# Decoder kernel on one core: the self attention and the cross attention share an identity and two buffers, and the first x and context of the cross attention are fetched before its phase begins

## The chip, the cores and the metric

The kernel runs on one core of one Trainium2 chip. The metric is the time of one execution in microseconds (us) on the device. An x of 16 batches of 256 tokens with 512 channels and a context of the same shape go in, a tensor like x comes out. All times below are from one core, since there is only one.

## What is computed

Two decoder layers, each with a self attention, a cross attention to the context and a feed-forward part, each on the layer norm of x and added to x:

```python
x = x + _L0_attn_ref(_layernorm(x), ...)              # 16 heads of 64, rotary, causal
x = x + _L0_xattn_ref(_layernorm(x), ctx, ctx, ...)   # 16 heads of 32, causal, no biases
x = x + _L0_ffn_ref(_layernorm(x), ...)               # 32 experts
x = x + _L1_attn_ref(_layernorm(x), ...)              # attention by normed q and k
x = x + _L1_xattn_ref(_layernorm(x), ctx, ctx, ...)
x = x + _L1_ffn_ref(_layernorm(x), ...)               # one FP8 linear
```

The change is in the first two of these. The cross attention is

```python
Q = _split_heads(query @ Wq.T); K = _split_heads(key @ Wk.T); V = _split_heads(value @ Wv.T)
attn = softmax(Q K / sqrt(32) + causal)
out = concat(attn @ V) @ Wo.T
```

## The kernel before, in words

**Phases.** `decoder` (L2218) runs five phases one after the other: `self0`, `cross0`, `experts`, `norm1` and `last`. Each opens a `Phase` (L37) that owns its SBUF tiles, its PSUM banks and its semaphores. When a phase ends, `Phase.clear` (L51) has GpSimd (POOL in the profile) clear and free the semaphores and then makes all engines meet at a barrier, so nothing of the next phase is issued before everything of this one is done. The output of a phase goes through DRAM: `self0` writes x1, which `cross0` reads.

**One phase.** `attention_phase` (L217) is the code of both `self0` (with `rotary` true) and `cross0` (false). The work of the 16 batches is a software pipeline: `over_batches` (L86) calls a body for r = -1, 0, a loop of 1 to 14, and then r = 15 and 16, where r = -1 starts batch 0 up. What each engine does in a body is a list written by hand in `ORDERS` (L167), a string of steps for each engine; a `+` behind a step means that it belongs to the next batch. All waits are on semaphores, and each engine works through its list strictly in order.

**What a phase needs before its first product.** The identity matrix (for transposes on TensorE, PE in the profile), x of batch 0, the weights, and for `cross0` the context of batch 0. SyncE (SP) issues all of these DMAs on one queue. The weights are float32 and are used as pairs of high and low parts: ScalarE (ACT) makes the high part (`high_pieces`, L609), VectorE (DVE) the difference (`low_pieces`, L708). The pieces of `cross0` are Wq, Wk, Wv and Wo, 1 MB each, in a staging tile `w_stage`. x goes through the layer norm on DVE (`norm_stats` L715, `apply_norm` L726, one power on POOL, L394), through the transposes on PE (`transposes_in`, L459), and then also into a high part on ACT (`high_parts`, L616) and a low part on DVE (`low_parts`, L734). The context, already transposed in DRAM, goes from `c_t` into `cTh` on ACT (`context_hi`, L621) and `cTl` on DVE (`context_lo`, L740).

**The order at the start of `cross0`.** SP: x of batch 0, identity, Wq, Wk, context, Wv, mask, Wo (L351 to L371). ACT: `high_pieces(1)` (L672, Wq), then from the body for r = -1 the steps C0, C1, X0, X1, and behind X1 the other pieces (L693). DVE: norm of batch 0, `low_pieces(1)` (L814, Wq), C0, C1, X0, X1, then Wk, Wv, Wo, then the key copies of Q0 and Q1 (`keys`, L761). PE: transposes, then Q0 (queries from x, keys from the context, `q_and_k` L497), Q1, and the first scores S0 (`scores`, L524).

**The end of `self0`.** Its buffer `x_t` is last read by the transposes of batch 15. Its buffer `raw` [128, 2, 2, 256] holds q and k before the rotation (`before_rotation` L628 writes it, `rotation` L745 reads it and counts `rot_mul`). `res` is the residual; the last store of x1 (L383) waits for the last output product.

## Time and profile before

| | us |
|---|---|
| median of 3 runs | 3495.65 (3493.59 to 3501.51) |
| the profiled execution's own time | 3496.94 |
| its span, first to last instruction | 3495.0 |
| `self0`, from 0 to the first DMA of `cross0` | 1096.32 |
| `cross0`, to the first DMA of `experts` | 637 |

The profiled execution was 1.94 us longer than its span. Busy shares over the span are PE 89%, weight loads of PE 66%, DVE 60%, ACT 40% and POOL 38%; the DMA engines moved 456.14 MB, a mean of 131 GB/s. In a timeline a row gives the start, the duration, the engine (SPq is the queue of SP), the line of the kernel, and what was written from what; what stands in brackets is how long the engine had been idle and which instruction or DMA released it. A DMA row of SP shows how long the issue took, not the transfer.

### The profile page before, as it was taken

How to read it: one execution, taken by the hardware profiler on the slowest of the kernel's cores; microseconds unless marked ns; L12 is line 12 of the kernel's file. 1: busy time of each engine (PE TensorE's matmuls, PEld its weight loads, DVE VectorE, ACT ScalarE, POOL GpSimd, SP SyncE). 2: the span in 40 equal slices, each digit the busy share in tenths (PEclk: the TensorE clock that was granted, in tenths of full speed). 3: DMA queues.
4: the chain of work that ended last, by engine and by line, in shares of the span. 5: the costliest groups of instructions: out<-in, count | busy, mean ns of one | idle time of the engine just before them, and what ended most of it. 6: DMA issues, size and time to landing. Idle time of an engine off the chain costs nothing. (4 is left out here: it accounts for less than half of the span.)

```text
span 3495.0 us, 72193 instructions
## 1 busy us (share of the span) xinstructions
PE 3095.4 (89%) x23768; PEld 2317.1 (66%) x23768; DVE 2081.2 (60%) x5225; ACT 1395.8 (40%) x4587; POOL 1324.8 (38%) x1995
## 2 busy tenths in 40 slices
PE   6999999999996999999758777777689996999997
PEld 5888888888885787787534333333367774676764
DVE  6666666766664878878652111111166676888886
ACT  4444444444433555555331111111011114777774
POOL 2554544544542444444310000000022224888886
PEclk9999999999997999999869889888899998999999
DMA  3001001001002121121269999999821113222221
GB/s 130 19 18 36 18 18 36 18 18 36 18 13 98 37 72 48 48 72 48 79 262 385 426 426 425 425 425 426 330 91 66 66 56 110 71 84 74 79 80 34
DMA packets 151161, 456.14 MB, mean 131 GB/s; under 512 B 13332, under 2 KB 65816, under 8 KB 130616
## 3 DMA queue, kind: packets, MB, share of 16 engines
q1 hardware_dynamic: 130104, 434.33, 32.1%
q10 hardware_dynamic: 20992, 20.98, 1.7%
q8 instruction: 36, 0.59, 0.1%
q14 instruction: 29, 0.24, 0.0%
HBM read 399.69 MB, written 55.57 MB: 130 GB/s over the span
## 5 line engine op out<-in xcount | busy, mean ns | idle before, releaser
L413 POOL TENSOR_TENSOR cross_prob<-cross_prob,cross_rsum 128x128 f32<-128x128 f32 (+1 forms) x512 | 255.5, 528 | 349.6 <-DVE cross_rsum L797 349.2
L413 POOL TENSOR_TENSOR self_prob<-self_prob,self_rsum 128x128 f32<-128x128 f32 (+1 forms) x512 | 285.4, 583 | 245.2 <-DVE self_rsum L797 245.1
L1791 POOL TENSOR_TENSOR last_prob<-last_prob,last_rsum 128x256 f32<-128x256 f32 x512 | 303.9, 624 | 112.9 <-DVE last_rsum L2127 110.7
L654 ACT ACTIVATE self_prob<-self_S,self_neg_max 128x128 f32<-128x128 f32 (+1 forms) x512 | 211.7, 425 | 199.9 <-DVE self_neg_max L789 199.8
L407 POOL TENSOR_TENSOR self_QK_T<-self_QK_T,self_turned 128x512 f32<-128x512 f32 x128 | 164.4, 1284 | 294.4 <-DVE self_QK_T L752 292.6
L1225 PE MATMUL experts_H<-moe_w,experts_tok 128*32 128x512 f32 x1024 | 165.1, 803 | 121.5 <-DMA moe_b<-in_L_ffn_w 110.2
L1448 POOL MEMSET norm_minus_half<- 128x2 f32 x1 | 0.1, 99 | 692.3 <-POOLq L53 692.3
L2006 ACT ACTIVATE last_prob<-last_S,last_neg_max 128x256 f32<-128x256 f32 x512 | 237.5, 488 | 41.4 <-DVE last_neg_max L2123 41.4
L654 ACT ACTIVATE cross_prob<-cross_S,cross_neg_max 128x128 f32<-128x128 f32 (+1 forms) x512 | 209.9, 428 | 76.0 <-DVE cross_neg_max L789 75.1
L1342 DVE COPY experts_hidT<-experts_T 128x512 f32<-128x512 f32 x32 | 22.1, 692 | 327.7 <-PE experts_T L1236 327.7
L1225 PEld LDWEIGHTS experts_H<-moe_w,experts_tok 128*32 128x32 f32 x1024 | 40.5, 141 | 225.9 <-issue 168.4
L2123 DVE TENSOR_REDUCE last_neg_max<-last_S 128x2 f32<-128x512 f32 x256 | 167.4, 681 | 23.3 <-PE last_S L1917 22.6
L1937 PE MATMUL last_T<-last_ident,last_prob 128*128 128x128 f32 x1024 | 167.1, 287 | 15.5 <-DVE last_probT L2132 12.7
L809 DVE SCALAR_TENSOR_TENSOR self_zTl<-self_Z,self_bv_c,self_zTh 128x256 fp32r<-128x256 f32 x128 | 61.3, 479 | 179.7 <-ACT self_zTh L670 179.7
L1937 PEld LDWEIGHTS last_T<-last_ident,last_prob 128*128 128x128 f32 x1024 | 116.0, 144 | 74.7 <-issue 44.5
L73 PE MATMUL self_A<-self_xTh,self_wqh 128*128 128x256 f32 x512 | 151.4, 296 | 15.7 <-DVE self_V L759 10.9
L1243 PE MATMUL experts_O<-moe_w,experts_hidT 128*32 128x512 f32 x1024 | 122.4, 620 | 40.0 <-DMA moe_w<-in_L_ffn_w 35.8
L789 DVE TENSOR_REDUCE self_neg_max<-self_S 128x1 f32<-128x128 f32 (+1 forms) x512 | 153.9, 348 | 4.8 <-issue 4.2
L789 DVE TENSOR_REDUCE cross_neg_max<-cross_S 128x1 f32<-128x128 f32 (+1 forms) x512 | 153.4, 350 | 1.1
L558 PE MATMUL cross_T<-cross_ident,cross_prob 128*128 128x128 f32 x768 | 133.0, 282 | 17.5 <-ACT cross_probT L661 11.2
L73 PE MATMUL self_A<-self_xTh,self_wkh 128*128 128x256 f32 x512 | 148.0, 289 | 0.0
L670 ACT ACTIVATE self_zTh<-self_Z,self_bv_c 128x256 fp32r<-128x256 f32 x128 | 60.8, 475 | 212.8 <-PE self_Z L575 212.8
(314 smaller groups left out, 9827.0 us busy)
## 6 DMA issues: line engine op xcount, KB each, us to landing
moe_w<-in_L_ffn_w SPq DMA_DIRECT2D x64, 4096.0 KB, 37.0
self_x_t<-in_x SPq DMA_DIRECT2D x16, 512.0 KB, 3.6
self_res<-in_x SPq DMA_DIRECT2D x16, 512.0 KB, 3.5
x<-self_res SPq DMA_DIRECT2D x16, 512.0 KB, 2.8
cross_x_t<-x SPq DMA_DIRECT2D x16, 512.0 KB
cross_c_t<-in_ctx SPq DMA_DIRECT2D x16, 512.0 KB, 6.2
cross_res<-x SPq DMA_DIRECT2D x16, 512.0 KB, 3.6
x<-cross_res SPq DMA_DIRECT2D x16, 512.0 KB, 2.8
```

Source lines behind the costliest of these rows:

```text
L73: pe.matmul(out, ah, bh, start=first, stop=False)
L407: pool.tensor_tensor(to, to, turned.rearrange("p a s -> p (a s)"), ALU.add).then_inc(rot_ok, 1)
L413: ins = pool.tensor_tensor(pr, pr, rsum[:, h, t:t + 1].to_broadcast([P, KQ[t]]), ALU.mult)
L558: mm = pe.transpose(TP[:, o:o + P], prob[:, h % NP, SOFF[t] + k * P:SOFF[t] + (k + 1) * P], ident[:, :])
L654: ins = act.activation(prob[:, h % NP, SOFF[t]:SOFF[t] + KQ[t]], SC[h % G][:, SOFF[t]:SOFF[t] + KQ[t]], ACT.Exp, bias=neg_max[:, h, t:t + ...
L789: ins = dve.tensor_reduce(neg_max[:, h, t:t + 1], SC[h % G][:, SOFF[t]:SOFF[t] + KQ[t]], AX.X, ALU.max, negate=True)
L1225: pe.matmul(HP[s][32 * n:32 * n + 32, :], tok[:, s, k, :], w1_s[s][:, k, n * 512:(n + 1) * 512], start=(k == 0), stop=False, tile_position ...
L1243: mm = pe.matmul(OP[s][32 * n:32 * n + 32, :], hidT[:, s, q, 32 * n:32 * n + 32], w2_s[s][:, n, q, :], start=(q == 0), stop=(q == NQ - 1), ...
L1791: ins = pool.tensor_tensor(pr, pr, rsum[:, h, t:t + 1].to_broadcast([P, S]), ALU.mult)
L1937: mm = pe.transpose(TP[:, o:o + P], prob[:, h % NP, t * S + k * P:t * S + (k + 1) * P], ident[:, :])
L2006: ins = act.activation(prob[:, h % NP, t * S:(t + 1) * S], SC[h % G][:, t * S:(t + 1) * S], ACT.Exp, bias=neg_max[:, h, t:t + 1], scale=1. ...
L2123: dve.tensor_reduce(neg_max[:, h, :], SC[h % G][:, :].rearrange("p (t k) -> p t k", t=T), AX.X, ALU.max, negate=True).then_inc(max_ok, 1)
```

## The change

A new class `Handover` holds three SBUF tiles and three semaphores that live through both phases: `ident`, `x_t` (the x buffer), and `spare`, which is `raw` in the self attention and `c_t` in the cross attention (the same 4 KB of each partition under two shapes). `decoder` opens it around the two phases.

```diff
+class Handover:
+    def __init__(self, nc, ctx, x_next, c_next):
+        self.x_next, self.c_next = x_next, c_next
+        self.ident = ctx.enter_context(nc.sbuf_tensor("front_ident", [P, P], F32))
+        self.x_t = ctx.enter_context(nc.sbuf_tensor("front_x_t", [P, T, D], F32))
+        self.spare = ctx.enter_context(nc.sbuf_tensor("front_spare", [P, 2, 2, S], F32))
+        self.ident_in, self.x_first, self.c_first = (nc.alloc_semaphore(name=f"front_{n}") for n in ("ident_in", "x_first", "c_first"))
...
-        ident = ph.sb("ident", [P, P])
-        x_t = ph.sb("x_t", [P, T, D])
+        ident, x_t, ident_in = over.ident, over.x_t, over.ident_in
+        if not rotary:
+            ph.sems += [over.ident_in, over.x_first, over.c_first]
...
-            raw = ph.sb("raw", [P, 2, 2, S])
+            raw = over.spare
...
-            c_t = ph.sb("c_t", [P, KD, S])
+            c_t = over.spare.rearrange("p a b s -> p (a b) s")
```

On SP, the cross attention no longer loads x, identity and context at its start. It waits for the two early transfers, which were issued in the body for the last batch of the self attention, and passes them on by incrementing its own semaphores:

```diff
-            sp.dma_start(x_t[:, :, :], x_in[0].rearrange("(t p) d -> p t d", p=P)).then_inc(x_ok, 16)
-            sp.dma_start(ident[:, :], consts["ident"]).then_inc(ident_in, 16)
+            if rotary:
+                sp.dma_start(x_t[:, :, :], x_in[0].rearrange("(t p) d -> p t d", p=P)).then_inc(x_ok, 16)
+                sp.dma_start(ident[:, :], consts["ident"]).then_inc(ident_in, 16)
             load_piece(0)
             load_piece(1)
             if not rotary:
-                sp.dma_start(c_t[:, :, :], ctxT[0].rearrange("(k p) s -> p k s", p=P)).then_inc(c_ok, 16)
+                sp.wait_ge(over.x_first, 16)
+                sp.sem_inc(x_ok, 16)
+                sp.wait_ge(over.c_first, 16)
+                sp.sem_inc(c_ok, 16)
             load_piece(2)
...
                     sp.dma_start(res[:, :, :], x_in[r].rearrange("(t p) d -> p t d", p=P)).then_inc(res_in, 16)
+                if rotary and isinstance(r, int) and r == n_batch - 1:
+                    sp.wait_ge(a_full, uses.at(("X", 1), r) + 1)
+                    sp.dma_start(x_t[:, :, :], over.x_next).then_inc(over.x_first, 16)
+                    sp.wait_ge(rot_mul, n_batch * 2 * NG)
+                    sp.dma_start(over.spare[:, :, :, :].rearrange("p a b s -> p (a b) s"), over.c_next).then_inc(over.c_first, 16)
```

On ACT the high part of Wq moves behind the two context steps, on DVE the low part of Wq likewise:

```diff
-            high_pieces(1)
+            if rotary:
+                high_pieces(1)
...
                         context_hi(key, n)
+                        if is_before(r) and key == ("C", 1):
+                            high_pieces(1)
...
-            low_pieces(1)
+            if rotary:
+                low_pieces(1)
...
                         context_lo(key, n)
+                        if is_before(r) and key == ("C", 1):
+                            low_pieces(1)
```

**How instructions move on SP**, from the last batch of the self attention to the last weight of the cross attention (`x<-self_res` is the store of x1, `w_stage` holds the cross attention's weights). Before:

```order
L383 DMA x<-self_res 128x2x512
L386 DMA self_res<-in_x 128x2x512
L383 DMA x<-self_res 128x2x512
...
L351 DMA cross_x_t<-x 128x2x512
L352 DMA cross_ident<-in_ident 128x128
L349 DMA cross_w_stage<-in_L_xattn_Wq 128x4x512
L349 DMA cross_w_stage<-in_L_xattn_Wk 128x4x512
L356 DMA cross_c_t<-in_ctx 128x4x256
L349 DMA cross_w_stage<-in_L_xattn_Wv 128x4x512
L359 DMA cross_mask_b<-in_mask_b 128x128
L349 DMA cross_w_stage<-in_L_xattn_Wo 128x4x512
```

Now:

```order
L400 DMA x<-self_res 128x2x512
L403 DMA self_res<-in_x 128x2x512
L407 DMA front_x_t<-x 128x2x512
L409 DMA front_spare<-in_ctx 128x4x256
L400 DMA x<-self_res 128x2x512
...
L361 DMA cross_w_stage<-in_L_xattn_Wq 128x4x512
L361 DMA cross_w_stage<-in_L_xattn_Wk 128x4x512
L361 DMA cross_w_stage<-in_L_xattn_Wv 128x4x512
L376 DMA cross_mask_b<-in_mask_b 128x128
L361 DMA cross_w_stage<-in_L_xattn_Wo 128x4x512
```

Three DMAs are gone from the start of the cross attention, two of them stand now between the last load of the residual and the last store of the self attention, and the identity is loaded once.

**On DVE**, at the start of the cross attention (`h` and `l` at the end of a name are the high and low part). Before:

```order
L729 TENSOR_SCALAR cross_x_t<-cross_x_t,cross_mv,cross_rstd 128x512 x2
L713 TENSOR_TENSOR cross_wql<-cross_w_stage,cross_wqh 128x2048
L743 TENSOR_TENSOR cross_cTl<-cross_c_t,cross_cTh 128x512 x2
L737 TENSOR_TENSOR cross_xTl<-cross_A,cross_xTh 128x512 x2
L713 TENSOR_TENSOR cross_wkl<-cross_w_stage,cross_wkh 128x2048
L713 TENSOR_TENSOR cross_wvl<-cross_w_stage,cross_wvh 128x2048
L713 TENSOR_TENSOR cross_wol<-cross_w_stage,cross_woh 128x2048
L766 COPY cross_QK_T<-cross_A 128x256
```

Now:

```order
L755 TENSOR_SCALAR front_x_t<-front_x_t,cross_mv,cross_rstd 128x512 x2
L769 TENSOR_TENSOR cross_cTl<-front_spare,cross_cTh 128x512 x2
L739 TENSOR_TENSOR cross_wql<-cross_w_stage,cross_wqh 128x2048
L763 TENSOR_TENSOR cross_xTl<-cross_A,cross_xTh 128x512 x2
L739 TENSOR_TENSOR cross_wkl<-cross_w_stage,cross_wkh 128x2048
L739 TENSOR_TENSOR cross_wvl<-cross_w_stage,cross_wvh 128x2048
L739 TENSOR_TENSOR cross_wol<-cross_w_stage,cross_woh 128x2048
L792 COPY cross_QK_T<-cross_A 128x256
```

The low part of the context stands ahead of that of Wq; the norm, the low parts of x and the other weights keep their places. ACT's order changes in the same way, the context's high part ahead of that of Wq. On PE and POOL the order is the same as before.

## Rows read from the trace of the kernel before

**Rows 1.** the page's part 1, the busiest engine: busy us, share, instructions
```profile
PE 3095.4 (89%) x23768; PEld 2317.1 (66%) x23768; DVE 2081.2 (60%) x5225; ACT 1395.8 (40%) x4587; POOL 1324.8 (38%) x1995
```

**Rows 2.** windows: us, busy time (count) of each engine, PEclk, DMA share, GB/s
```profile
1096.32:1112.91 16.59, 1.94 (x9) 1.57 (x9) 7.48 (x13) 5.12 (x6) 0.80 (x2) 0.52 0.93 323
...
1112.91:1121.06 8.15, 8.00 (x49) 7.57 (x49) 7.03 (x4) 4.69 (x4) 0.00 (x0) 0.73 0.55 193
```

**Rows 3.** timeline of SP: start us, us, queue, line, DMA; around the phase change
```profile
1092.46 0.39 SPq L383 DMA_DIRECT2D x<-self_res  x1
...
1096.32 0.37 SPq L351 DMA_DIRECT2D cross_x_t<-x  x1
...
1096.74 0.46 SPq L352 DMA_DIRECT2D cross_ident<-in_ident  x1
...
1097.25 0.43 SPq L349 DMA_DIRECT2D cross_w_stage<-in_L_xattn_Wq  x1
...
1098.27 0.52 SPq L356 DMA_DIRECT2D cross_c_t<-in_ctx  x1
...
1099.87 4.34 SPq L359 DMA_DIRECT2D cross_mask_b<-in_mask_b  x1
...
1104.25 0.44 SPq L349 DMA_DIRECT2D cross_w_stage<-in_L_xattn_Wo  x1
```

**Rows 4.** timeline of DVE, PE, ACT, 1100 to 1113 us; [idle before <- releaser]
```profile
1100.04 1.29 DVE L718 BATCH_NORM_STATS2 cross_stats<-cross_x_t 128x6 f32<-128x512 f32 x2 [7.61 <-DMA cross_x_t<-x]
...
1102.70 1.00 DVE L729 TENSOR_SCALAR cross_x_t<-cross_x_t,cross_mv,cross_rstd 128x512 f32<-128x512 f32 x2 [0.89 <-POOL cross_rstd L394]
...
1103.85 1.94 PE L465 MATMUL cross_A<-cross_ident,cross_x_t 128*128 128x128 f32 x8 [12.24 <-DVE cross_x_t L729]
...
1104.78 1.91 ACT L614 ACTIVATE cross_wqh<-cross_w_stage 128x2048 fp32r<-128x2048 f32 x1 [27.37 <-DMA cross_w_stage<-in_L_xattn_Wq]
...
1106.73 2.29 DVE L713 TENSOR_TENSOR cross_wql<-cross_w_stage,cross_wqh 128x2048 fp32r<-128x2048 f32 x1 [3.02 <-ACT cross_wqh L614]
...
1109.70 1.15 ACT L626 ACTIVATE cross_cTh<-cross_c_t 128x512 fp32r<-128x512 f32 x2 [3.00 <-DMA cross_c_t<-in_ctx]
...
1110.36 1.29 DVE L743 TENSOR_TENSOR cross_cTl<-cross_c_t,cross_cTh 128x512 fp32r<-128x512 f32 x2 [1.34 <-ACT cross_cTh L626]
...
1110.75 1.06 ACT L619 ACTIVATE cross_xTh<-cross_A 128x512 fp32r<-128x512 f32 x2
...
1111.57 1.28 DVE L737 TENSOR_TENSOR cross_xTl<-cross_A,cross_xTh 128x512 fp32r<-128x512 f32 x2
...
1112.91 0.58 PE L73 MATMUL cross_A<-cross_xTh,cross_wqh 128*128 128x256 f32 x1 [7.12 <-DVE cross_xTl L737]
```

**Rows 5.** the same timeline, 1111 to 1122 us
```profile
1111.71 1.91 ACT L614 ACTIVATE cross_wkh<-cross_w_stage 128x2048 fp32r<-128x2048 f32 x1
...
1118.06 2.29 DVE L713 TENSOR_TENSOR cross_wol<-cross_w_stage,cross_woh 128x2048 fp32r<-128x2048 f32 x1
...
1120.26 0.42 DVE L766 COPY cross_QK_T<-cross_A 128x256 f32<-128x256 f32 x1
...
1121.06 0.94 PE L536 MATMUL cross_S<-cross_QK_T 32*128 32x128 f32 x16
```

**Rows 6.** DMA issues, 13 to 25 us: KB each, us from issue to landing
```profile
self_V<-in_L_attn_W_Q SPq DMA_DIRECT2D x1, 1024.0 KB, 5.7
...
self_V<-in_L_attn_W_V SPq DMA_DIRECT2D x1, 1024.0 KB, 4.9
```

**Rows 7.** windows, columns as in rows 2, while the cross attention's weights arrive
```profile
1104.00:1112.00 8.00, 1.79 (x8) 1.38 (x7) 3.93 (x4) 4.21 (x6) 0.00 (x0) 0.50 1.04 381
```

**Rows 8.** timeline of DVE and SP in the last batch of the self attention
```profile
1035.39 0.89 DVE L752 TENSOR_TENSOR self_QK_T<-self_raw,self_cosT 128x512 f32<-128x512 f32 x1
...
1053.41 0.38 SPq L386 DMA_DIRECT2D self_res<-in_x  x1
```

**Rows 9.** windows, columns as in rows 2, the 15 us behind the first scores
```profile
1121.06:1136.00 14.94, 12.88 (x101) 11.03 (x101) 11.85 (x41) 8.24 (x36) 5.56 (x11) 0.89 0.00 1
```

More of the change, by code:

```diff
@@ L214 @@
 }
+class Handover:
[5 more added lines that the diff above has]
+        self.ident_in, self.x_first, self.c_first = (nc.alloc_semaphore(name=f"front_{n}") for n in ("ident_in", "x_first", "c_first"))
 def attention_phase(nc, name, n_batch, x_in, x_out, consts, wq, wk, wv, wo, d_head, causal, order,
-                    ctxT=None, bq=None, bk=None, bv=None, bo=None, rope=None):
+                    over, ctxT=None, bq=None, bk=None, bv=None, bo=None, rope=None):
     rotary = rope is not None
@@ L307, in attention_phase @@
             bo_r = ph.sb("bo_r", [P, D])
-        ident_in = ph.sem("ident_in")
         const_in = ph.sem("const_in")
@@ L2220, in scratch @@
         return nc.dram_tensor(name, shape, F32, kind="Internal").ap()
+    x1, x2, x4 = (scratch(f"x{i}", (n_batch, S, D)) for i in (1, 2, 4))
+    front = ExitStack()
+    over = Handover(nc, front, x1[0].rearrange("(t p) d -> p t d", p=P), a["ctx_1024"][0].rearrange("(k p) s -> p k s", p=P))
     def self0(x, y):
         attention_phase(nc, "self0", n_batch, x, y, c, a["L0_attn_W_Q"], a["L0_attn_W_K"], a["L0_attn_W_V"], a["L0_attn_W_O"],
-                        64, True, "self", bq=a["L0_attn_b_Q"], bk=a["L0_attn_b_K"], bv=a["L0_attn_b_V"], bo=a["L0_attn_b_O"],
+                        64, True, "self", over, bq=a["L0_attn_b_Q"], bk=a["L0_attn_b_K"], bv=a["L0_attn_b_V"], bo=a["L0_attn_b_O"],
                         rope=(c["cosT"], c["sinT"]))
@@ L2227, in cross0 @@
         attention_phase(nc, "cross0", n_batch, x, y, c, a["L0_xattn_Wq"], a["L0_xattn_Wk"], a["L0_xattn_Wv"], a["L0_xattn_Wo"],
-                        32, True, "cross0", ctxT=a["ctx_1024"])
+                        32, True, "cross0", over, ctxT=a["ctx_1024"])
     E, HID = a["L0_ffn_w1"].shape[0], a["L0_ffn_w1"].shape[2]
@@ L2247, in last @@
                    a["L1_xattn_bv"], a["L1_xattn_bo"], a["L1_ffn_bias"], "last")
-    x1, x2, x4 = (scratch(f"x{i}", (n_batch, S, D)) for i in (1, 2, 4))
-    self0(a["x"], x1)
-    cross0(x1, x2)
+    with front:
+        self0(a["x"], x1)
+        cross0(x1, x2)
     experts(x2)
```

## The prediction

> **What bounds the kernel now.** I read the page first: PE is busy for 3095 of 3495 us [rows 1], so over the run PE sets the pace, and a change that leaves its work alone can only fill PE's idle time. The change touches none of PE's 23768 products; it moves DMAs and two conversions at one place, the passage from `self0` to `cross0`. So the second view is the windows of that passage: from the first DMA of `cross0` at 1096.32 to the first product at 1112.91 are 16.59 us in which PE works 1.94 us [rows 2]. This is all that the change can reach. What I add up is therefore when the product Q0 starts, counted from that first DMA, which I call T0.
>
> The third view is the timeline of the stretch. SP issues x, identity, Wq, Wk, context, Wv in this order [rows 3]. Then two lines of work run [rows 4]. The line of x: x is there at T0 + 3.72 (1100.04), the norm ends at T0 + 7.38, the transposes run from T0 + 7.53 to 9.47. The line of Wq and the context: ACT gets Wq at T0 + 8.46 (1104.78), DVE makes the low part from 10.41 to 12.70, and ACT waits 3.00 us more for the context, at T0 + 13.38. Only then come the context's parts and, behind them on both engines, the parts of x that were ready since 9.47; the low ones start at T0 + 15.25, and PE starts 1.34 us later, at T0 + 16.59. The last wait to end is thus the context's DMA, and before it Wq's. With the context early, Wq's is left.
>
> **The change, part by part.**
>
> *The DMAs taken away from the start.* 0.5 MB of x, 64 KB of identity and 0.5 MB of context leave the queue, and Wq is its first transfer. No row shows such a transfer first in this place, so I bound it. From below: a 1 MB weight of the self attention took 4.9 us from issue to landing, another 5.7 [rows 6]. From above: Wq took 7.53 us here from its issue (1097.25) to its use, with x and identity in front. My value: the first 0.5 MB will come as x did, in 3.72 us, and the second at the 381 GB/s of the following stretch [rows 7], 0.524 / 0.381 = 1.38 us; together **5.1 us**. It lies near the lower rows, and I stay with it because those had, as Wq now has, a queue with little in front of them.
>
> The page "DMA: Bandwidth & Descriptors" of the Trainium skill, section Bandwidth, measured 6.15 us for a transfer of 1 MB. The two rows of this trace lie below that; by the page's figure Wq would be 1.05 us later than in my sum and the gain as much smaller.
>
> *The hand-over on SP.* x counts as there when SP has issued Wq and Wk, about T0 + 1.1 (1097.25 to 1098.27 is 1.02 us for these two issues). The norm takes 3.66 us as before (1100.04 to 1103.70), so it ends at T0 + 4.8, and the transposes at 6.9. The context's high part runs from about T0 + 1.2 to 2.4 on ACT, its low part from 4.8 to 6.1 on DVE, both inside the wait for Wq: cost nothing, as long as Wq is later than T0 + 4.2 or so.
>
> *The line that remains.* Wq's high part from T0 + 5.1 to 7.0 (1.91 us), the low part from 7.05 (1.95 us behind, as 1104.78 to 1106.73), x's low parts 2.20 us later (the pace of two such steps, 1118.06 to 1120.26 [rows 5]), at T0 + 9.25; x's high parts run on ACT from 7.0 to 8.1 and are in time. PE starts 1.34 us later, at **T0 + 10.6** instead of 16.59: **6.0 us** earlier. With Wq at 4.9 it is 6.2, with Wq at 7.53 it is 3.6.
>
> *What is late next.* Q0 and Q1 take PE 8.15 us [rows 2], so S0 comes at T0 + 18.7. It needs the key copy of Q0, which stands on DVE behind the low parts of Wk, Wv and Wo. At 381 GB/s each further weight comes 2.75 us after the last: Wk at 7.9, Wv at 10.6, Wo at 13.4 (Wk's conversion, at 1111.71 before [rows 5], follows x's high parts at 8.1). Then ACT converts Wo from 13.4 to 15.3, DVE from 15.35 to 17.55, and the copy (0.42 us) ends at about T0 + 18.0, 0.7 us ahead of S0. Before, it ended at 1120.68 with S0 at 1121.06 [rows 5]. So this doesn't take the gain back, but a Wo that comes over 0.7 us later would. The issue of the mask, which held SP for 4.34 us behind six transfers [rows 3], has three 1 MB transfers in front now, and the issue of Wo moves forward.
>
> *The DMAs added to the end of `self0`.* SP is at that place at 1053.8, behind the load of the residual (issued at 1053.41). Both conditions hold by then: the last rotation ended at 1036.28 [rows 8], and the transposes of batch 15 ran in the body before. So neither wait holds SP, nothing is queued behind them but the last store, issued at 1092.46, 39 us later, and 1 MB takes 5 to 6 us [rows 6]. I cost them at nothing. If that cover were gone, the store would be later by as much, and T0 with it.
>
> *The rest.* Sharing the tiles adds no instruction; one DMA and its 64 KB are saved, three semaphores stay longer. The extra increments on SP cost less than an issue (0.4 us) and delay only Wv, which has 10 us. Zero.
>
> *PE's clock.* PE's first run of products had a mean granted clock of 0.73 [rows 2]: of its 8.15 us 4.4 were at 1.2 GHz, the rest at 2.4. Wholly at 2.4 GHz it would take 5.95 us (2.2 less), wholly at 1.2 GHz 11.9 (3.75 more). I take it as unchanged: PE is idle for 9.7 us ahead of the transposes instead of 12.24 [rows 4], after which the clock was at 1.2 GHz already.
>
> **Sum:** 6.0 us less. Against the profiled execution's own 3496.94 that is 3490.9; that execution was 1.3 us above the median of 3495.65, so the forecast for the median is **3489.7**. A measurement of this kernel can tell 0.2%, 7.0 us, from no change. The forecast is 0.17%: real by the trace, but inside that band.
>
> **The rivals.**
>
> *A, as above,* gain 4.6 to 7.0 us: 3488.7 to 3491.0, likeliest 3489.7. Chance 0.50. For it: both waits that end last hang on bytes that leave the queue.
>
> *B, Wq comes late all the same.* The first bytes of the phase might be slow whatever they are, and Wk, right behind, might share the engines with Wq. With Wq at 7.53 the gain is 3.6, the time 3492.1. For it: 323 GB/s over the whole stretch against 381 in its later part [rows 2, 7]. Against it: rows 6. Chance 0.11.
>
> *C, the clock of the first batch plays along.* In the 15 us behind S0 the mean granted clock is 0.89 [rows 9]: about 3.3 us at 1.2 GHz in the midst of work, which cost some 1.7 us. When the steps of this first batch stand otherwise to each other, since DVE has its weights done earlier, such a piece can vanish: 6.0 + 1.7 = 7.7 us, 3488.0. Chance 0.30, with what a spread of the runs of 8 us (3493.59 to 3501.51) adds on this side.
>
> The page "TensorE: Matmul & The Clock Gate" of the Trainium skill, Part 1, says that the number of products in the slow clock varies from run to run of the same kernel. By that C may come in one run and not in the next; one trace can't show this.
>
> *D, nothing comes of it.* The start of `cross0` is only shifted into a wait further on, in its first batch. Time 3495.6. Against it: PE is busy for 12.9 of the 14.9 us there [rows 9], so the others follow it, and its idle time is too short to swallow 6 us. Chance 0.05.
>
> *E, slower.* The other side of C: with the transposes earlier and then a second pause, PE might stay at 1.2 GHz from Q0 to 1136, the end of rows 9. Of its busy time in there 3.75 us (8.15 less 4.4) and 9.6 us (12.88 less 3.3) were at 2.4 GHz, and each of these would take one more: 13.3 more, less the 6.0 that is 7.3 us slower, 3503. It decides from 6.0 us of such work done at the low clock in addition, and is seen as slower by 0.2% from 13.0. Against it: the clock rose within Q0 and Q1 after a longer pause. Chance 0.04.
>
> **How the numbers follow.** Faster by over 0.2% is C, 0.30; slower E, 0.04; within 0.2% A, B and D, 0.66. The predicted time is A's, 3489.7. The range takes in A, B and C with 1 to 3 us of the spread of medians on each side, 3485 to 3494; D and E lie outside.
>
> **What would show it.** In the changed profile: (1) the first DMA of `cross0` within 0.5 us of 1096.3; (2) the early fetches issued near 1054 and landed before 1062; (3) Wq's conversion on ACT 5.1 us after T0 (B: 7.5); (4) the first product Q0 at T0 + 10.6 and S0 at T0 + 18.7; (5) `cross0` from its first DMA to that of `experts` 6 us shorter than 637, with the same length of the steady batches; (6) all later phases as long as before. The prediction is wrong if Q0 starts later than T0 + 12, if DVE's key copy and not PE's work precedes S0, or if the gain at S0 isn't found at the end of `cross0`.

## The result, and the profile after

| us | before | changed |
|---|---|---|
| median of 20 runs each | 3494.94 (3486.39 to 3501.51) | **3488.47** (3483.91 to 3494.54) |
| the profiled execution's own time | 3496.94 | 3487.01 |
| its span | 3495.0 | 3485.0 |
| T0, the first DMA of `cross0` | 1096.32 | 1098.38 |
| `cross0`, T0 to the first DMA of `experts` | 637.35 | 630.61 |

The ratio is 0.9982, with a 95% interval of 0.9976 to 0.9988: 6.3 us less (4.2 to 8.4). That is within 0.2% of the time before, and forecast were 6.0 us less and 3489.7; the interval excludes that nothing changed, but it is too wide to tell a gain of 4.7 us from one of 6.0.

**The work is the same.** The busiest engine of the changed kernel's page answers to [rows 1]: PE has 3090.1 us where it had 3095.4 (16 of its matmuls left no record in this trace), DVE and POOL are within 1.4 us of before.

```profile
PE 3090.1 (89%) x23752; PEld 2316.5 (66%) x23768; DVE 2080.6 (60%) x5225; ACT 1398.2 (40%) x4587; POOL 1326.2 (38%) x1995
```

**The passage.** The windows from T0 to the first product and from there to the first scores, to be read against [rows 2]:

```profile
1098.38:1109.68 11.30, 1.94 (x8) 1.57 (x9) 7.45 (x14) 5.90 (x7) 0.80 (x2) 0.50 0.91 320
1109.68:1118.07 8.39, 8.39 (x49) 8.26 (x49) 6.97 (x4) 4.14 (x3) 0.00 (x0) 0.66 0.74 263
```

The stretch in which PE had 1.94 us of work is 11.30 us long instead of 16.59; PE, DVE and POOL are busy in it as long as before (ACT has one step of the next weight more), so what went is waiting. Q0 and Q1 take 8.39 us where it was 8.15, all of it products without a gap. The timeline of SP shows the queue, against [rows 3, 8]:

```profile
1056.60 0.38 SPq L403 DMA_DIRECT2D self_res<-in_x  x1
1057.02 0.47 SPq L407 DMA_DIRECT2D front_x_t<-x  x1
1057.53 0.47 SPq L409 DMA_DIRECT2D front_spare<-in_ctx  x1
1094.55 0.39 SPq L400 DMA_DIRECT2D x<-self_res  x1
1098.38 0.37 SPq L361 DMA_DIRECT2D cross_w_stage<-in_L_xattn_Wq  x1
...
1099.91 0.89 SPq L376 DMA_DIRECT2D cross_mask_b<-in_mask_b  x1
1100.84 0.52 SPq L361 DMA_DIRECT2D cross_w_stage<-in_L_xattn_Wo  x1
```

The two early fetches follow the residual without a pause, 37 us ahead of the store. From store to T0 it is 3.83 us, as before (1092.46 to 1096.32, 3.86). The mask's issue, which held SP for 4.34 us, takes 0.89. Now the two lines of work, in the timeline of ACT, DVE and PE, against [rows 4]:

```profile
1099.38 1.29 DVE L744 BATCH_NORM_STATS2 cross_stats<-front_x_t 128x6 f32<-128x512 f32 x2 [4.87 <-SPq L371]
1099.45 1.15 ACT L649 ACTIVATE cross_cTh<-front_spare 128x512 fp32r<-128x512 f32 x2 [19.32 <-SPq L373]
...
1102.96 1.29 DVE L769 TENSOR_TENSOR cross_cTl<-front_spare,cross_cTh 128x512 fp32r<-128x512 f32 x2
1103.20 1.94 PE L488 MATMUL cross_A<-front_ident,front_x_t 128*128 128x128 f32 x8 [9.51 <-DVE front_x_t L755]
1104.19 1.91 ACT L637 ACTIVATE cross_wqh<-cross_w_stage 128x2048 fp32r<-128x2048 f32 x1 [3.59 <-DMA cross_w_stage<-in_L_xattn_Wq]
1106.13 2.29 DVE L739 TENSOR_TENSOR cross_wql<-cross_w_stage,cross_wqh 128x2048 fp32r<-128x2048 f32 x1 [1.88 <-ACT cross_wqh L637]
1108.34 1.28 DVE L763 TENSOR_TENSOR cross_xTl<-cross_A,cross_xTh 128x512 fp32r<-128x512 f32 x2
1109.68 0.58 PE L73 MATMUL cross_A<-cross_xTh,cross_wqh 128*128 128x256 f32 x1 [4.55 <-DVE cross_xTl L763]
```

The releasers in the brackets tell the story. x and context are released by an increment of SP (L371, L373) and no longer by a DMA; the only DMA that an engine waits for is Wq's, for which ACT waits 3.59 us with the context's high part already made. From there the chain has no gap: high part, low part 1.94 us behind, x's low parts 2.21 later, PE 1.34 later. In the rows after that the other weights arrive at the forecast's pace, 2.7 to 2.8 us each, but all as late as Wq was (Wv at T0 + 11.23 instead of 10.6, Wo at 14.07 instead of 13.4), against [rows 5]:

```profile
1109.61 1.91 ACT L637 ACTIVATE cross_wvh<-cross_w_stage 128x2048 fp32r<-128x2048 f32 x1 [0.74 <-DMA cross_w_stage<-in_L_xattn_Wv]
1112.45 1.91 ACT L637 ACTIVATE cross_woh<-cross_w_stage 128x2048 fp32r<-128x2048 f32 x1 [0.92 <-DMA cross_w_stage<-in_L_xattn_Wo]
1114.39 2.29 DVE L739 TENSOR_TENSOR cross_wol<-cross_w_stage,cross_woh 128x2048 fp32r<-128x2048 f32 x1 [0.36 <-ACT cross_woh L637]
1116.60 0.42 DVE L792 COPY cross_QK_T<-cross_A 128x256 f32<-128x256 f32 x1
1118.07 0.94 PE L559 MATMUL cross_S<-cross_QK_T 32*128 32x128 f32 x16
```

ACT waits 0.74 and 0.92 us for Wv and Wo; the key copy ends at 1117.02, 1.05 us ahead of S0, so PE's products and not DVE set S0. The landing of the same transfers, in the DMA issues from 1095 to 1125 us (KB each, us from issue to landing), against [rows 6]:

```profile
cross_w_stage<-in_L_xattn_Wq SPq DMA_DIRECT2D x1, 1024.0 KB, 5.8
cross_w_stage<-in_L_xattn_Wk SPq DMA_DIRECT2D x1, 1024.0 KB, 8.0
cross_w_stage<-in_L_xattn_Wv SPq DMA_DIRECT2D x1, 1024.0 KB, 10.1
cross_w_stage<-in_L_xattn_Wo SPq DMA_DIRECT2D x1, 1024.0 KB, 11.6
```

Wq took 5.8 us. "DMA: Bandwidth & Descriptors" of the Trainium skill, section Bandwidth, measured 6.15 us for 1 MB, as the busy time of the DMA engines for a load issued from GpSimd; this trace, from the issue on SP to the landing, is 0.35 us below it, and above the 5.1 us that the forecast was built on.

**Where the time went between the two first profiles.** The spans differ by 10.0 us, more than the runs do. The differences by stage, from the start times of the DMAs that open them: T0 2.06 later; `cross0` 6.74 shorter; the routing behind it 0.43, `experts` 1.15, `norm1` 2.84 and `last` 0.90 shorter. The change touches only the first two, so more executions of both kernels were needed to tell what is its own.

### The profile page after: what moved, and what is told of

It is laid out like the page before. It is cut to its first block and busy times, and to the rows that moved or that the text cites. A ratio compares the mean times of both kernels' runs of the same rounds, so it can differ in the third digit from the quotient of the medians.

```text
span 3485.0 us, 72178 instructions
## 1 busy us (share of the span) xinstructions
PE 3090.1 (89%) x23752; PEld 2316.5 (66%) x23768; DVE 2080.6 (60%) x5225; ACT 1398.2 (40%) x4587; POOL 1326.2 (38%) x1995
## 5 line engine op out<-in xcount | busy, mean ns | idle before, releaser
L1966 PE MATMUL last_T<-last_ident,last_prob 128*128 128x128 f32 x1024 | 166.8, 287 | 15.4 <-DVE last_probT L2161 12.7
L581 PE MATMUL cross_T<-front_ident,cross_prob 128*128 128x128 f32 x768 | 132.7, 282 | 17.6 <-ACT cross_probT L684 11.3
```

Source lines behind the costliest of these rows:

```text
L581: mm = pe.transpose(TP[:, o:o + P], prob[:, h % NP, SOFF[t] + k * P:SOFF[t] + (k + 1) * P], ident[:, :])
L1966: mm = pe.transpose(TP[:, o:o + P], prob[:, h % NP, t * S + k * P:t * S + (k + 1) * P], ident[:, :])
```

## The experiments

Every stage below is read in the same way in each trace: Wq is the start of its high part on ACT, Q0 and S0 are PE's first product and first scores, "first store" is the first store of `cross0`'s output, all counted from that trace's T0.

| trace | T0 | Wq | Q0 | S0 | first store | S0 to it | `cross0` | span |
|---|---|---|---|---|---|---|---|---|
| before | 1096.32 | 8.46 | 16.59 | 24.74 | 91.16 | 66.42 | 637.35 | 3495.0 |
| b3_before_trace | 1095.54 | 7.76 | 15.32 | 23.82 | 90.43 | 66.61 | 634.90 | 3486.5 |
| b4_before_trace | 1094.81 | 8.84 | 16.23 | 24.43 | 90.92 | 66.49 | 636.87 | 3489.6 |
| changed | 1098.38 | 5.81 | 11.30 | 19.69 | 86.30 | 66.61 | 630.61 | 3485.0 |
| a1_again | 1098.41 | 5.90 | 11.39 | 19.82 | 86.44 | 66.62 | 630.88 | 3492.7 |
| c2_after | 1098.51 | 5.77 | 11.25 | 19.73 | 86.36 | 66.63 | 632.69 | 3496.8 |
| a2_old_order | 1094.75 | 5.77 | 12.46 | 20.17 | 86.71 | 66.54 | 631.28 | 3486.0 |
| a3_only_x | 1096.74 | 5.77 | 13.14 | 20.99 | 86.05 | 65.06 | 630.81 | 3484.2 |
| a4_only_c | 1096.90 | 6.90 | 12.39 | 20.50 | 87.15 | 66.65 | 633.25 | 3488.7 |
| b1_reload | 1098.29 | 8.75 | 16.30 | 24.26 | 89.29 | 65.03 | 633.45 | 3488.2 |
| b2_weights_early | 1091.86 | 1.02 | 8.21 | 16.12 | 82.78 | 66.66 | 628.40 | 3485.1 |
| c1_converted | 1098.70 | | 7.06 | 14.25 | 79.01 | 64.76 | 620.70 | 3479.5 |
| d1_pitch | 1098.41 | 5.73 | 11.22 | 19.67 | 86.29 | 66.62 | 630.79 | 3493.6 |
| d2_place | 1095.51 | 5.77 | 11.25 | 18.60 | 83.63 | 65.03 | 629.88 | 3484.1 |

**a1_again: the changed kernel once more.** No edit.

> The changed kernel a second time, for the others of this chip to be compared with. If the gain is the passage alone: product Q0 starts 11.3 us after the first DMA of the cross attention, the cross attention is 6.7 us shorter than before (630.6 against 637.35), and the self attention's 2.2 us more of the first profile (all lost between 30 and 90 us at a granted clock of 0.77 and 0.94) come or go by chance. If the early fetches or the new places of the tiles cost the self attention something, its 1098.4 comes again. Time 6 us below before.

Measured: 3487.86 against 3494.33, ratio 0.9986 (0.9977 to 0.9994). The passage is the same to 0.1 us, and so is T0, 1098.41.

**a2_old_order: both fetches early, but Wq converted ahead of the context on ACT and DVE, as before.**

```diff
-            if rotary:
-                high_pieces(1)
+            high_pieces(1)
...
-                        if is_before(r) and key == ("C", 1):
-                            high_pieces(1)
```

(and the same for `low_pieces`).

> Both early fetches kept, but Wq converted ahead of the context again. Theory (the line Wq, low part of Wq, low part of x sets Q0): the two context parts, 1.20 us from start to start on DVE, come back between Wq's low part and x's, so Q0 starts at T0 + 12.5 instead of 11.3 and about 1.2 us of the gain go. Rival (PE or the key copy bounds what follows): Q0 later by 1.2 us, S0 as in the changed kernel.

Measured: 3490.68, ratio 0.9988 (0.9979 to 0.9997). Q0 starts at T0 + 12.46, 1.16 us later than in the changed kernel. The timeline of ACT and DVE shows where:

```profile
1100.52 1.91 ACT L637 ACTIVATE cross_wqh<-cross_w_stage 128x2048 fp32r<-128x2048 f32 x1 [23.69 <-DMA cross_w_stage<-in_L_xattn_Wq]
...
1102.46 2.29 DVE L736 TENSOR_TENSOR cross_wql<-cross_w_stage,cross_wqh 128x2048 fp32r<-128x2048 f32 x1 [3.04 <-ACT cross_wqh L637]
...
1104.67 1.29 DVE L766 TENSOR_TENSOR cross_cTl<-front_spare,cross_cTh 128x512 fp32r<-128x512 f32 x2
1105.87 1.28 DVE L760 TENSOR_TENSOR cross_xTl<-cross_A,cross_xTh 128x512 fp32r<-128x512 f32 x2
```

The context's low parts (1.29 us, 1.20 from start to start) stand between Wq's and x's although their data had been there for a long time; in the changed kernel they ran in DVE's wait for Wq. The swap is worth what it moves out of the chain, 1.2 us at Q0. At S0 0.48 us of it is left, and in the runs it is inside the interval.

**a3_only_x: only x and the identity come early, in the old order of conversions.**

```diff
-                sp.wait_ge(over.c_first, 16)
-                sp.sem_inc(c_ok, 16)
+                sp.dma_start(c_t[:, :, :], ctxT[0].rearrange("(k p) s -> p k s", p=P)).then_inc(c_ok, 16)
...
-                    sp.wait_ge(rot_mul, n_batch * 2 * NG)
-                    sp.dma_start(over.spare[:, :, :, :].rearrange("p a b s -> p (a b) s"), over.c_next).then_inc(over.c_first, 16)
```

> Only x and the identity come early, the context is loaded behind Wk as before, with the old order of steps. Theory: Wq at T0 + 5.8 as in the changed kernel, the context 1.5 MB behind it at 381 GB/s, T0 + 9.9, and Q0 3.2 us behind that (as 1109.70 to 1112.91): T0 + 13.1, a gain of 3.5 at Q0. Rival (x's 0.5 MB are what matters and the context is hidden): the whole gain of 5.3.

Measured: 3485.88, ratio 0.9981 (0.9972 to 0.9989). Q0 at T0 + 13.14: Wq is there at 5.77, and behind its high part ACT waits 2.25 us for the context.

```profile
1102.51 1.91 ACT L634 ACTIVATE cross_wqh<-cross_w_stage 128x2048 fp32r<-128x2048 f32 x1 [23.97 <-DMA cross_w_stage<-in_L_xattn_Wq]
...
1106.67 1.15 ACT L646 ACTIVATE cross_cTh<-front_spare 128x512 fp32r<-128x512 f32 x2 [2.25 <-DMA front_spare<-in_ctx]
```

Its median is 2.0 us below a1_again's, though PE starts 1.8 us later: behind S0 it had a higher granted clock (below), and its first store comes at 86.05, 0.4 us ahead. The two intervals overlap. Medians of runs that spread over 9 to 12 us don't rank a2, a3, a4 and the changed kernel; for single steps the traces have to.

**a4_only_c: only the context and the identity come early, in the new order.**

```diff
+            sp.dma_start(x_t[:, :, :], x_in[0].rearrange("(t p) d -> p t d", p=P)).then_inc(x_ok, 16)
...
-                sp.wait_ge(over.x_first, 16)
-                sp.sem_inc(x_ok, 16)
...
-                    sp.dma_start(x_t[:, :, :], over.x_next).then_inc(over.x_first, 16)
```

> Only the context and the identity come early; x is loaded at the start of the cross attention ahead of Wq. Theory: Wq is there 1.3 to 2.6 us later than in the changed kernel (0.5 MB less in front than before, 64 KB of short pieces less), at T0 + 7.2 to 8.2, and Q0 5.5 us behind it: T0 + 12.7 to 13.7, a gain of 2.9 to 3.9. Rival (the context alone ends the last wait, so it brings all): Q0 at T0 + 11.3.

Measured: 3489.87, ratio 0.9989 (0.998 to 0.9998). Wq is used at T0 + 6.90, 1.1 us later than with nothing in front, and Q0 comes at 12.39; both are somewhat earlier than the 7.2 to 8.2 and 12.7 to 13.7 expected. The gains at Q0, against the mean 16.05 of the three traces of before, are 2.9 us for x alone, 3.7 for the context with the new order, 3.6 for both without it, 4.7 for all: they don't add up, since each removes the last wait only down to the next one.

**b1_reload: the early fetches are made, but what they bring is loaded again as before.** The old order of conversions; x, identity and context of batch 0 come again at the start of `cross0`. All that is left of the change is its cost.

```diff
+            if not rotary:
+                sp.wait_ge(over.x_first, 16)
+                sp.wait_ge(over.c_first, 16)
+                sp.wait_ge(over.ident_in, 16)
+            sp.dma_start(x_t[:, :, :], x_in[0].rearrange("(t p) d -> p t d", p=P)).then_inc(x_ok, 16)
+            sp.dma_start(ident[:, :], consts["ident"]).then_inc(ident_in if rotary else ident_again, 16)
...
+                sp.dma_start(c_t[:, :, :], ctxT[0].rearrange("(k p) s -> p k s", p=P)).then_inc(c_ok, 16)
...
```

> Both early fetches are made in the last batch of the self attention, but the cross attention loads x, identity and context again at its start, in the old order of steps. Theory: the early fetches are hidden, so their cost is nil and their use is all of the gain: Wq at T0 + 8.5, Q0 at T0 + 16.6, the first store of the cross attention at T0 + 91, time as before (3494.3, ratio 1.000). Rival (the sharing or the fetches themselves change something, such as the self attention's length): a time below or above before with Q0 at 16.6.

Measured: 3492.58 against 3493.68, ratio 0.9999 (0.999 to 1.0008); Q0 at T0 + 16.30 and S0 at 24.26, as before. Two more transfers in the last batch of `self0`, the shared tiles and the semaphores cost nothing that can be measured (the interval reaches some 3 us to either side), and bring nothing either.

**b3_before_trace and b4_before_trace: the kernel before, twice more.** No edit.

> The kernel before a second time, for its trace. The cross attention's end (from its 14th store to the first DMA of the experts) was 58.03 before and 56.15 to 56.44 in four of the five traces since, 57.77 in one. If that comes with the change, it is 58.0 here; if by chance of the clock in the last products, 56 may come here as well. Q0 at T0 + 16.6, first store at T0 + 91, self attention 1094.7 to 1098.4.

> The same as b3, a third trace of the kernel before: a second draw of the clock in the last products, and of the start of the self attention (the first store at 139.2 to 141.6 so far).

Measured: Q0 at T0 + 15.32 and 16.23. The first transfers of the phase are not equally fast in each execution: Wq's use lies between T0 + 7.76 and 8.84. The trace on which the forecast was made had the longest passage of the three. In the means of three traces each, the change brings 4.7 us at Q0 (16.05 to 11.31), 4.6 at S0 (24.33 to 19.75), 4.5 at the first store (90.84 to 86.37) and 5.0 at the end of `cross0` (636.37 to 631.39).

The last of these holds a piece that is chance. From the 14th store to the first DMA of `experts` a trace takes either 56.0 to 56.5 or 57.7 to 58.0 us: before 58.03, 56.45 and 58.02, changed 56.18, 56.15 and 57.72. In the pair of first profiles this is 1.85 of the 6.74 us. It is PE's clock: in the 8 us that begin 40 us behind the 14th store the granted clock is 1.00 in the eight short traces and 0.87 to 0.91 in the six long ones, and for the same 398 products PE is busy for 45.2 to 45.4 us in the former and 46.9 to 47.0 in the latter.

**b2_weights_early: Wq, Wk and Wv are fetched early as well**, as soon as the last batch of `self0` is done with three of its buffers, which both phases then share:

```diff
+                    for i, done in ((2, s_full), (1, t_full), (0, pv_ok)):
+                        sp.wait_ge(done, n_batch * H)
+                        sp.dma_start(over.stage(i), over.w_next[i]).then_inc(over.w_first[i], 16)
...
```

> Wq, Wk and Wv too are fetched in the last batch of the self attention, into its V, prob and QK_T buffers once they are read for the last time; only Wo and the mask are loaded at the start. Theory: Wq's DMA was the last wait; then the norm of x and DVE's own work are next: norm done at T0 + 3.9, context's low part to 5.1, Wq's to 7.3, x's first, Q0 at T0 + 8.7 (2.6 below the changed kernel's 11.3), S0 at 16.8 and the key copy ahead of it; 3485 us. Rival (Q0 was not bound by Wq's DMA): Q0 at 11.3 again. If the first batch takes back what comes at S0, as the kernel with x alone suggests (S0 1.3 us later than the changed kernel's, first store 0.25 earlier), the first store stays at T0 + 86.

Measured: 3485.71, ratio 0.9975 (0.9966 to 0.9984). Wq is used at T0 + 1.02, Q0 starts at 8.21 and the first store comes at 82.78, 3.6 us ahead of the changed kernel's. So Wq's DMA was indeed the last wait in the changed kernel. What is left in front of Q0 are norm and transposes, which end at T0 + 5.6 (x is passed on before SP issues anything), and on DVE the low part of Wq, which starts at T0 + 4.67 behind that of the context and holds those of x back until 6.87.

**c1_converted: Wq, Wk, Wv and the context are fetched and also split into high and low parts in `self0`**, by ACT behind its last `z` step and by DVE ahead of its two last output steps. The weight tiles, the x parts of `self0` and the context parts of `cross0` are shared between the phases:

```diff
+                        if rotary and isinstance(r, int) and r == n_batch and key[1] == 0:
+                            for j in range(2):
+                                dve.wait_ge(over.c_hi, j + 1)
+                                dve.tensor_tensor(over.xc[1][:, 2 * j:2 * j + 2, :], over.c_part(j), over.xc[0][:, 2 * j:2 * j + 2, :], ALU.subtract).then_inc(over.c_lo, 1)
+                            for i in range(3):
+                                dve.wait_ge(over.w_hi, i + 1)
+                                dve.tensor_tensor(over.w[i][1][:, :, 0:512], over.stage(i), over.w[i][0][:, :, 0:512], ALU.subtract).then_inc(over.w_lo, 1)
                         output(key, n)
...
```

> Wq, Wk, Wv and the context are not only fetched but also split into high and low parts in the last batch of the self attention, on ACT and DVE between the last high part of z and the last outputs, where DVE waits 8.4 us for PE; the weights' tiles are shared by both phases. Theory: no DMA and no conversion but Wo's is left ahead of Q0, so the norm and the transposes of x are the bound: Q0 at T0 + 7.4 to 7.7, S0 at about 15.4, first store near T0 + 82, T0 itself no later than in other traces; 9 us below before. Rival (the conversions run into the last outputs of the self attention, DVE's 8 us being too short): T0 or the last store of the self attention later by up to 5 us, the gain gone.

> The changed kernel a third time, on the same chip as c1, to size the change by more runs and a third trace. Q0 at T0 + 11.3, S0 at 19.7, first store at 86.4, the end of the cross attention either 56.2 or 57.8 by the clock. By the mean of the traces (before: Q0 at 16.59, 15.32 and 16.23, first store at 91.16, 90.43 and 90.92) the change is worth 4.5 us; if the end of the phase belongs to it, 6.3.

Measured, with the changed kernel (c2_after) beside it on the same chip: **3481.51** for c1_converted and 3490.85 for c2_after, against 3494.96; ratios 0.996 (0.9946 to 0.9973) and 0.9983 (0.9974 to 0.9992). This is the best version: 13.5 us below before, more than twice the change's own gain. Its passage, in two pieces of the timeline of DVE, the end of `self0` and the start of `cross0`:

```profile
1083.03 2.29 DVE L897 TENSOR_TENSOR front_wql<-front_q,front_wqh 128x2048 fp32r<-128x2048 f32 x1 [1.02 <-ACT front_wqh L746]
...
1087.44 2.29 DVE L897 TENSOR_TENSOR front_wvl<-front_v,front_wvh 128x2048 fp32r<-128x2048 f32 x1
1089.64 0.68 DVE L831 TENSOR_TENSOR self_res<-self_A,self_res 128x512 f32<-128x512 f32 x1
1093.98 0.69 DVE L831 TENSOR_TENSOR self_res<-self_A,self_res 128x512 f32<-128x512 f32 x1 [3.65 <-PE self_A L75]
...
1104.24 1.47 DVE L791 TENSOR_TENSOR cross_xTl<-cross_A,cross_xTh 128x512 fp32r<-128x512 f32 x2 [1.98 <-ACT cross_xTh L659]
```

DVE makes the low parts while PE still has the last products of `self0`. The first output step starts right behind them, but the second, on which the last store rests, still waits 3.65 us for PE, so the store is not later (1094.70; 1094.55 in the changed kernel). In `cross0` x's low parts wait for its high parts, and those for the transposes: Q0 is at T0 + 7.06 and S0 at 14.25. Q0, S0 and the first store (79.01) are all earlier than the 7.4 to 7.7, 15.4 and 82 expected. The first store is 7.35 us ahead of c2_after's. Of these 4.2 are there at Q0, 1.3 more came between Q0 and S0 at a granted clock of 0.79 instead of 0.66, and 1.9 behind S0, at 1.00 instead of 0.89 (below); against b2_weights_early, whose weights come early too, the conversions alone bring 1.15 us at Q0 and 1.9 at S0.

**d1_pitch and d2_place: an open point of c1_converted.** Its steady batches of `cross0` take 37.36 us (means of 11, from store to store) where all the other traces, the two below included, have 37.53 to 37.59, with the same instructions in the same order. The two kernels test whether the layout of the weight tiles does it.

```diff
-        wqs = [ph.sb(f"wq{i}", [P, KD, HD], F32R) for i in "hl"]
-        wks = [ph.sb(f"wk{i}", [P, KD, HD], F32R) for i in "hl"]
+        wqs = [ph.sb(f"wq{i}", [P, KD, 1024], F32R)[:, :, 0:HD] for i in "hl"]
+        wks = [ph.sb(f"wk{i}", [P, KD, 1024], F32R)[:, :, 0:HD] for i in "hl"]
```

d2_place has a tile `[P, KD * 1024]` there, whose first half is used with the old spacing.

> The changed kernel with the cross attention's four tiles wqh, wql, wkh, wkl declared [128, 4, 1024] and used in their first 512 columns, so that the four parts of one partition lie 4 KB apart instead of 2 KB; nothing else is changed. If the spacing inside the weight tiles is what made the steady batches of c1_converted shorter, the products of Q and K take 277 to 281 ns instead of 280 to 283 (303 to 299 for wqh), a steady batch of the cross attention 37.36 us instead of 37.55, and the median is 2 us below the changed kernel. If it is something else of that kernel (the conversions that are gone, the shared tiles), the batch stays at 37.55 and the median is the changed kernel's.

> As d1_pitch, but each of the four tiles is 4096 columns long and its first 2048 are used as before: the tiles lie as in d1_pitch, the spacing inside is the old 2 KB. If the spacing decides, this is the changed kernel: 37.55 us for a steady batch. If it is where the tiles lie, this one shows the 37.36 us as well.

Measured: 3488.9 and 3490.65, ratios 0.9982 (0.9972 to 0.9991) and 0.9987 (0.9977 to 0.9996): the changed kernel both times. The steady batches take 37.56 and 37.57 us, as in the changed kernel. The groups of PE's products between 1200 and 1600 us, of d1_pitch and then of c1_converted (busy us, mean ns):

```profile
L73 PE MATMUL cross_A<-cross_xTh,cross_wqh 128*128 128x256 f32 x166 | 50.4, 303 | 0.0
L75 PE MATMUL cross_A<-cross_xTh,cross_wql 128*128 128x256 f32 x165 | 46.6, 283 | 0.0
```

```profile
L73 PE MATMUL cross_A<-cross_xTh,front_wqh 128*128 128x256 f32 x176 | 52.7, 299 | 0.0
...
L75 PE MATMUL cross_A<-cross_xTh,front_wql 128*128 128x256 f32 x176 | 48.7, 277 | 0.0
```

So neither the spacing inside Wq's and Wk's tiles nor this other place of theirs is the cause, and of each expectation the branch with 37.36 us fell. The products from Wq are 3 to 6 ns shorter in c1_converted, those from Wk 0 to 2 (the lower counts of d1_pitch are records missing from its trace, not products). A batch has 16 of each of the three kinds of products from Wq, which by this estimate alone come to 0.2 us, about the whole difference. What shortens them stays open: c1_converted also places Wv, the context's parts and three more tiles otherwise, and this was not tried alone.

What d2_place showed instead is the piece of clock of rival C. Three windows of the same length, the 14.94 us behind S0, in the changed kernel, in d2_place and in a3_only_x, to be read against [rows 9]:

```profile
1118.07:1133.01 14.94, 12.88 (x99) 10.89 (x99) 11.83 (x41) 8.36 (x36) 5.56 (x11) 0.89 0.00 1
```

```profile
1114.11:1129.05 14.94, 12.90 (x120) 10.79 (x120) 12.82 (x44) 8.35 (x36) 5.87 (x12) 1.00 0.01 1
```

```profile
1117.73:1132.67 14.94, 12.88 (x120) 10.81 (x120) 12.80 (x44) 8.37 (x36) 5.88 (x12) 1.00 0.00 1
```

PE is busy for the same 12.9 us, but does 120 products in it at a granted clock of 1.00 and 99 at 0.89, where a piece ran at 1.2 GHz. The piece does not fall into the midst of work, as the forecast had it. Some 8 us behind S0 PE stands idle for 2.06 us and waits for DVE, in the changed kernel and in d2_place alike:

```profile
1128.34 0.52 PE L581 MATMUL cross_T<-front_ident,cross_prob 128*128 128x128 f32 x3 [2.06 <-DVE cross_probT L828]
```

```profile
1124.38 0.41 PE L581 MATMUL cross_T<-front_ident,cross_prob 128*128 128x128 f32 x2 [2.04 <-DVE cross_probT L828]
```

Up to the pause both have a granted clock of 1.00. Behind it the changed kernel runs at 0.53 for 3 us (1128.84 to 1131.84), and d2_place stays at 1.00. The same pause is thus followed by a drop of the clock in some kernels and not in others; why is not shown. The price is in the column "S0 to it" of the table: ten traces have 66.42 to 66.66 us, the four without the piece (a3_only_x, b1_reload, c1_converted, d2_place) 64.76 to 65.06, some 1.6 us less. d2_place has in addition the earlier rise of the clock in Q0 and Q1 (7.35 us instead of 8.39), which puts S0 1.1 us earlier. There the key copy of DVE ended at 1114.05, 0.06 us ahead of S0: the next limit that the forecast named had been reached.

## Why the prediction was right, and where its steps were off

**The chain.** Right. The two waits that ended last before, for the context and for Wq, were those that counted: with x and the context early PE starts 4.7 us earlier in the means, with each alone 2.9 and 3.7, with neither 0 (b1_reload). What was left hung on Wq's DMA (b2_weights_early).

**The term of Wq was mis-sized.** Forecast was T0 + 5.1, and the rows of 4.9 and 5.7 us [rows 6] were named as bounds from below, though the second lies above the value chosen; it was the better guide. Measured was 5.73 to 5.90 in the seven traces with Wq first in the queue (the three of the changed kernel, a2, a3, d1, d2), so 0.7 us of the forecast 6.0 were never there. Behind Wq the steps had the forecast lengths to 0.1 us: with 5.81 the sum gives T0 + 11.3, which is what came.

**The base was one trace.** The forecast subtracted from 16.59, and two more traces of before had 15.32 and 16.23. Against their mean the gain at Q0 is 4.7 us and not the 5.3 of the first pair. Together with Wq this turns 6.0 into 4.7, just inside the 4.6 to 7.0 given for rival A. So it is in part luck that the forecast 6.0 and the measured 6.3 lie so close: the mechanism accounts for 4.7 us at Q0 and 5.0 at the end of `cross0` (where 0.8 is the chance of the last products), and the rest is not resolved in an interval of 4.2 to 8.4. The range of 3485 to 3494 was wide enough for a gain of 1 us to lie in it.

**The hand-over and the two conversions of the context.** Right: they lie in the wait for Wq and cost nothing. Norm from T0 + 1.0 to 4.7, transposes to 6.8 (forecast 1.1, 4.8, 6.9); the context's low part from 4.6 (4.8).

**What is late next.** The order of the limits was right, the arrival of Wo was not: ACT had it at T0 + 14.07 and not at 13.4, which is the lateness of Wq once more. The key copy ended at T0 + 18.6 (forecast 18.0) and left 1.05 us instead of 0.7, since S0 was itself a microsecond later, at 19.69 (18.7). The stall of the mask's issue shrank from 4.34 to 0.89 us.

**PE's clock in Q0 and Q1.** "Unchanged" was nearly so: a granted clock of 0.66 instead of 0.73 and 0.24 us more.

**The early fetches.** Nil, as forecast, and shown by b1_reload. They were issued at 1057 and not at 1054, because the whole of `self0` ran later in this trace.

**T0 missed.** Point (1) of the forecast said 1096.3 within 0.5 us; it was 1098.38, and 1098.41 and 1098.51 in the other two traces of the same kernel, against 1094.81 to 1096.32 before. The difference arises at the start of `self0`, where the change has no instruction: the first store of x1 comes at 137.9 to 139.4 in the three traces of before and at 141.5 to 141.8 in the three of the changed kernel, and from there to T0 it is 956.7 to 957.1 us in all six. The windows from 30 to 90 us, of the changed kernel and then of before:

```profile
30.00:60.00 30.00, 19.09 (x163) 17.75 (x165) 20.14 (x35) 11.64 (x27) 6.80 (x7) 0.77 0.26 91
60.00:90.00 30.00, 28.16 (x253) 23.39 (x246) 21.09 (x56) 14.06 (x48) 14.77 (x22) 0.94 0.06 19
```

```profile
30.00:60.00 30.00, 19.07 (x174) 17.51 (x172) 19.96 (x34) 11.14 (x27) 7.55 (x7) 0.83 0.24 86
60.00:90.00 30.00, 28.01 (x256) 24.07 (x252) 22.97 (x61) 14.22 (x49) 14.69 (x23) 1.00 0.06 19
```

The granted clock is 0.77 and 0.94 against 0.83 and 1.00. Each of the 14 traces has one pair or the other. 0.77 and 0.94, with T0 from 1096.74 to 1098.70: the three of the changed kernel, a3, b1, c1, d1. 0.83 and 1.00, with T0 from 1091.86 to 1096.90: the three of before, a2, a4, b2, d2. So it goes with no part of the change: d2_place is the changed kernel with four tiles elsewhere and has the higher pair, b1_reload has nothing of the gain and the lower. Nor is it the chip: on three chips kernels with either pair were traced. What decides it is not settled; the three traces of one kernel agreed each time, so it may hang on where a program's tiles or instructions lie. If the 2.9 us between the means of T0 were in the timed runs too, then the gain of `cross0` (5.0) would leave 2.1 at the end, and the runs give more: 3488.47, 3487.86 and 3490.85 are 6.5, 6.5 and 4.1 us below the medians of before beside them. On one chip, d1_pitch with its T0 of 1098.41 has a lower median than d2_place with 1095.51. With a spread of 10 to 18 us in the runs of the changed kernel that isn't a proof in either direction.

**The later phases.** `norm1` took 378.3 to 381.5 us and `last` 590.4 to 596.3 in the traces of all kernels, so the 3.7 us that they gave in the first pair are no more than the spread between executions.

**Rivals.** B fell: Wq was at T0 + 5.8, not 7.5. D fell: of 4.7 us at Q0 4.5 were left at the first store. E fell: the clock rose within Q1. C did not come in the three traces of the changed kernel, whose window behind S0 has the 0.89 of [rows 9]. Its premise, a piece in the midst of work, was wrong: the piece follows a pause of 2.06 us. That such a piece can vanish, and brings 1.6 us (1.7 forecast), four other kernels show. "TensorE: Matmul & The Clock Gate" of the Trainium skill, Part 1, has the number of products in the slow clock vary from run to run of one kernel: in the last products of `cross0` the traces bear this out (58.0 or 56.5 us in three of the same kernel), in its first batch the three traces of each kernel were alike.

## What to carry to other kernels

Where a phase opens with a queue of loads, count for each engine which load it waits for last, and take out of the queue all that stands in front of it: the gain ends at the next wait, so size the change by that one and not by the bytes saved. Conversions that no longer wait must also be moved out from between the late data and its user (1.2 us here), and once x and the context are early, the weights and their conversions can follow (together a further 9.3 us at the medians here). In the pair of traces this second step was 12.0 us by the end of `cross0`: 4.2 at Q0, 1.3 more at S0, 1.9 behind S0 and 1.8 in the last products, each of these three with a higher granted clock, and some 2.9 in the steady batches for a reason that is open. Only the 4.2 are shown to belong to it. Take two or three traces of the kernel before for a forecast of a few microseconds: the stretch in question varied by 1.3 us in executions of the same kernel, a quarter of what was to be gained.

## What the runs showed that I had not expected

- The time from a phase's first DMA to its use is not fixed: Wq's use lay at T0 + 7.76, 8.46 and 8.84 in three executions of the kernel before, but within 0.17 us (5.73 to 5.90) in the seven where it stood first in the queue.
- An issue on SP waits by what is queued: with six transfers in front the mask took 2.71 to 4.63 us (b1_reload and the three traces of before), with the three weights alone 0.89 to 1.35 (the changed kernel in its three traces, a2_old_order, d1_pitch, d2_place). The bytes alone don't tell it: with 3.5 MB in front it was 2.26 in a3_only_x and 0.81 in a4_only_c.
- The same work of PE takes one of two times with the granted clock, with nothing between: 56.0 to 56.5 or 57.7 to 58.0 us for the end of `cross0`, 64.8 to 65.1 or 66.4 to 66.7 from S0 to the first store. Each such step is a third of the change's gain. In the first batch it comes behind a pause of PE of 2.06 us, which is there whether the clock falls or not.
- The 11 steady batches of c1_converted took 1.9 to 2.5 us less than in the other kernels, by products from Wq 3 to 6 ns shorter; two layouts of the weight tiles left them as they were.
